# A graph kernel with the mixer's products ahead of the scatter in TensorE's step

### What is the reference?

```python
e_exp = jnp.exp(e - e_max[dst])
denom = jax.ops.segment_sum(e_exp, dst, num_segments=N)
msg = h[src] * (e_exp / (denom[dst] + 1e-16))[:, :, None]
out = jax.ops.segment_sum(msg, dst, num_segments=N)
...
x = x + _L0_gnn_ref(xn, edge_index, ...) + _L0_mix_ref(xn[None], ...)[0]
x = x + _L0_ffn_ref(_layernorm(x)[None], ...)[0]
...                      # the same for layer 1: _L1_gnn_ref, _L1_mix_ref, _L1_ffn_ref
```

### Which lines change?

In `edges_beside_mix`, in TensorE's list, the first three scatter products of a group move from ahead of `turn_hot` and the mixer's products to behind both. The fourth product stays last. No instruction is added or removed, and the other engines' lists are the same.

```diff
             for g in range(NG):
                 if g + 2 < NG:
                     edges.spread_dst(pe, g + 2)
-                edges.scatter(pe, g, range(3))
                 if g + 3 < NG:
                     edges.turn_hot(pe, g + 3)
                 mix.on_tensor(pe, g)
+                edges.scatter(pe, g, range(3))
                 edges.scatter(pe, g, [3])
```

### What does the profiler show before the change?

How to read it: one execution, slowest core, us unless ns; L and a number is a source line. 1 busy time by engine, 2 the same in 40 slices (tenths; PEclk the granted TensorE clock), 3 DMA queues, 4 the chain that set the end, 5 groups by cost and what they waited for, 6 DMA issues and landing times. The chain is left out here.

```text
span 2780.0 us, 34524 instructions
## 1 busy us (share of the span) xinstructions
PE 1888.4 (68%) x8587; PEld 1398.0 (50%) x8588; DVE 1480.2 (53%) x4156; ACT 579.2 (21%) x1454; POOL 1282.1 (46%) x1406
## 2 busy tenths in 40 slices
PE   0696777776644399999950596778877887045980
PEld 0464555555534366766640354656656665044660
DVE  4446887888783323333323345657667677534221
ACT  0431322322203011111101232122222221131220
POOL 0326777777751011111126533657667676212435
PEclk9997999999975599999985798789989998555555
DMA  2003333333413511111122113323223233124333
GB/s 78 29 27 96 105 99 101 105 99 99 108 45 97 207 31 34 34 32 32 34 66 59 39 47 90 88 79 95 78 79 94 79 98 90 48 75 133 93 83 93
DMA packets 120926, 215.27 MB, mean 77 GB/s; under 512 B 27471, under 2 KB 85191, under 8 KB 120558
## 3 DMA queue, kind: packets, MB, share of 16 engines
q0 software_dynamic: 55248, 139.51, 19.1%
q1 hardware_dynamic: 65566, 74.44, 8.5%
HBM read 179.21 MB, written 34.58 MB: 77 GB/s over the span
## 5 line engine op out<-in xcount | busy, mean ns | idle before, releaser
L721 POOL DMA_INDIRECT b_got<-source_rows,win_src x832 | 870.7, 1047 | 399.0 <-issue 225.5
L757 PE MATMUL b_ps_m<-b_got,b_hot 128*128 128x264 f32 (+1 forms) x1664 | 520.1, 442 | 278.6 <-DVE b_got L843 278.6
L757 PEld LDWEIGHTS b_ps_m<-b_got,b_hot 128*128 128x128 f32 x1664 | 323.1, 212 | 343.7 <-DVE b_got L843 298.3
L853 DVE TENSOR_TENSOR l_acc<-l_acc,b_ps_m 125x264 f32 (+1 forms) x832 | 350.5, 421 | 60.1 <-PE b_ps_m L757 51.1
L762 ACT CAST b_hot_t<-b_ps_t 128x512 bf16<-128x512 f32 x208 | 121.7, 585 | 780.0 <-PE b_ps_t L735 780.0
L843 DVE TENSOR_TENSOR b_got<-b_got 128x1024 f32<-128x1024 f32 x208 | 253.4, 1218 | 1.2 <-ACT b_got L766 1.2
L1890 POOL COPY x_idx<-f_token 128x1 int32 (+1 forms) x115 | 21.0, 182 | 421.4 <-PE x_ps_x L1948 321.7
L1956 PE MATMUL x_ps_h<-f_w,x_xt 128*128 x448 | 204.4, 599 | 0.6 <-ACT x_xt L2003 0.6
L1974 PE MATMUL x_ps_y<-f_w,x_ht 128*128 x896 | 202.8, 379 | 1.1 <-DVE x_ht L2027 1.1
L2034 DVE TENSOR_TENSOR x_y<-x_ps_y,f_b 128x256 f32<-128x256 f32 x56 | 23.7, 424 | 301.6 <-PE x_ps_y L1974 301.6
L1974 PEld LDWEIGHTS x_ps_y<-f_w,x_ht 128*128 128x128 f32 x896 | 165.9, 190 | 21.6 <-issue 1.3
(11 more groups left out here) (297 smaller groups left out, 3122.2 us busy)
## 6 DMA issues: line engine op xcount, KB each, us to landing
f_w<-in_L_ffn_W SPq DMA_DIRECT2D x16, 1024.0 KB, 12.6
results<-x_y SPq DMA_DIRECT2D x112, 128.0 KB, 1.7
b_got<-source_rows,win_src POOLq DMA_INDIRECT x832, 2.8
f_b<-in_L_ffn_b SPq DMA_DIRECT2D x1, 4096.0 KB, 21.2
normed_rows<-g_xs SPq DMA_DIRECT2D x10, 375.0 KB
source_rows<-p_row SPq DMA_DIRECT2D x25, 132.8 KB
source_rows<-p_row SPq DMA_DIRECT2D x25, 128.9 KB
x<-in_x SPq DMA_DIRECT2D x1, 3125.0 KB
```

What stands on the lines that cost most here:

```text
L721: pool.indirect_dma_start(out=self.got[:, r, j, :], out_offset=None, in_=self.rows, in_offset=bass.IndirectOffsetOnAxis(ap=src[:, j:j + 1] ...
L757: pe.matmul(self.ps_m[:, n % 3, 0:wide], self.hot[:, g % 5, j, :], self.got[:, g % self.ring, j, 0:wide], start=True, stop=True).then_inc( ...
L853: dve.tensor_tensor(at, at, self.ps_m[0:P, n % 3:n % 3 + 1, 0:D + self.heads], ALU.add).then_inc(self.added, 1)
```

### How fast was the old version?

| | before |
|---|---|
| median of 3 runs | 2770.87 us (2769.91 to 2777.19) |
| the profiled execution's time | 2781.77 us, span 2780.0 us |
| mean granted TensorE clock | 0.825 |
| TensorE matmul / weight load busy | 68% / 50% |
| VectorE busy | 53% |
| ScalarE busy | 21% |
| GpSimd busy | 46% |
| gathers of L721 (both layers) | 832, 870.7 us busy, mean 1047 ns; idle before them for issue 225.5 us, 0.27 us each |
| products of L757 (scatter) | 1664, 520.1 us busy; idle before them 278.6 us, ended by the weighing of L843 |
| weighing of L843 | 208, 253.4 us busy, mean 1218 ns |

### Faster or slower?

Faster: a run takes 2.6% less time than it did.

The changed kernel took 2703.7 us (2701.58 to 2705.27, 4 runs) against 2774.03 us of the kernel before on the same chip. The ratio is 0.9742, with a 95% interval of 0.9714 to 0.9769: faster by 70.3 us. The profiled execution took 2704.1 us.

The account below looks back on a forecast made before the run. It took GpSimd's gathers to bound layer 0 (0 to 5 us gain) and a loop through TensorE, VectorE and the weighing to bound layer 1; 2771 - 48 = about 2723 us, range 2675 to 2775.

Parts of the forecast that it names:

- GpSimd's gathers bound layer 0, so it gains 0 to 5 us: Layer 0: GpSimd's gathers are the limit, TensorE's idle time costs nothing, so filling it gives 0 to 5 us.
- Layer 1 runs in a loop and the change cuts it: Layer 1, 6.7 us a step against 5.6 in layer 0: transposes and mixer products no longer wait for the weighing.
- the loop's path: Layer 1: weighing behind VectorE's mixer pieces, these behind TensorE's previous product, that behind the previous scatter, that behind the previous weighing.
- 0.6 us of TensorE's wait comes back in some 80 steps, 48 us: Layer 1: of TensorE's 1.07 us wait a step, 0.6 us is regained in some 80 loaded steps, 48 us.
- the sum, 2723 us: Whole kernel: 2771 us less layer 1's 48 us gives about 2723 us, the likeliest time.
- GpSimd's pace bounds the gain at some 90 us: Layer 1: all of it at GpSimd's pace, 5.3 us a step, would give some 90 us and no more.
- The fourth scatter must wait for a first add, and that returns part of the gain: Layer 1: the fourth scatter's wait for a first add is no longer covered, returning part of the gain; no separate size.
- The strongest way to be slower: products that now hold up the scatters: Mixer products waiting for a bank or ScalarE delay scatters: 0.3 us in 104 steps, 31 us, about 2802 us; slower: 0.13.

### Why the forecast held, and what its reason missed

The main cause of the 70.3 us is that the transposes of the one-hot matrices no longer stand behind the scatters in TensorE's list. ScalarE's copy of them stands ahead of its mixer work, so before the change that work waited for the weighing by way of scatters and transposes. With the transposes alone moved, the kernel took 2702.56 us against 2768.07 us of the kernel before on the same chip, 65.5 us less. With TensorE's list untouched and ScalarE's list alone changed, so that its mixer work stands ahead of its copy of the transposes, it took 2713.41 us on that chip, 54.7 us less. The mixer's products, which give the change its name, added nothing that shows beside the transposes: the full change took 2703.7 us against 2774.03 us. Moved without the attention products they were worth some 10 us (2691.9 us on the chip of the 2702.56 us), for a cause that was not followed up.

- *GpSimd's gathers bound layer 0, so it gains 0 to 5 us.* Right: 4.6 us, between the layer's first weighing and its last, in one execution of each kernel.
- *Layer 1 runs in a loop and the change cuts it.* Right as to the loop, and the pace rose from 15 to 18 steps in 100 us in the middle of the layer. The step that failed is the loop's path: "these behind the product of TensorE's previous step, and that behind the previous scatter" ("these" are VectorE's mixer pieces, behind which the weighing stands). VectorE's 53.7 us of waiting for attention products (81.9 us over the layer) was read as the product being issued too late, and the transposes, though named among what the change frees, had no part in the loop. The trace shows a link that is missing there, ScalarE. In one slow step of the kernel before (9.43 us from weighing to weighing) the attention product itself waited 1.17 us for a bank that ScalarE empties, and ScalarE had sat 5.69 us in front of the transposes. In 8 of VectorE's 21 waits for attention the product had waited for such a bank, and VectorE waited 61.7 us more for ScalarE's copies directly. Leaving the attention products behind the scatters while all else moved gave 2691.9 us, no loss at all.
- *0.6 us of TensorE's wait comes back in some 80 steps, 48 us.* Too small. From its first weighing to its last, layer 1 became 73.1 us shorter over 103 steps, 0.71 us each. TensorE's wait for the weighing was not what was to be regained: with ScalarE's list alone changed it fell only from 117.1 to 93.6 us and the kernel still gained 54.7 us. So it is partly luck that the sum, 2723 us, came within 20 us of the measured 2703.7 us: it scales a wait that is not the cause.
- *GpSimd's pace bounds the gain at some 90 us.* Right in kind. Layer 1 took 563.4 us after the change, against 104 x 5.3 = 551 us of gathers with their issue, and VectorE's wait for gathered rows rose from 14.5 to 47.7 us. With a quarter of layer 1's gathers taken from GpSimd and fixed rows in their place, the changed kernel took 2667.57 us, and with the transposes alone ahead 2645.09 us, where the kernel before took 2775.38 us.
- *The fourth scatter must wait for a first add, and that returns part of the gain.* Hardly: 8.3 us of that wait within 400 us of layer 0, none listed in layer 1.
- *The strongest way to be slower: products that now hold up the scatters.* The mechanism is real, only too small to turn the sign. VectorE's wait for scatters in layer 1 rose from 42.0 to 82.5 us. With a quarter of GpSimd's gathers in layer 1 left out, moving the products as well as the transposes cost 22.5 us (2645.09 to 2667.57 us). With all gathers the two orders end within 2 us of each other (2702.56 and 2703.7 us, on different chips), so GpSimd's pace may hide the cost there.

What stays open is the share of TensorE's clock. Its mean granted clock over layer 1 rose from 0.89 to 0.96 (0.94 with the transposes alone moved, and 0.94 with ScalarE's two items swapped), and in the step of 9.43 us it was 0.51, nearly all of it at 0.50, the lower of its two levels (1.2 and 2.4 GHz). Taken step by step, from weighing to weighing, layer 1 of the kernel before has 67 steps at a granted clock of 1.00, 5.56 us in the mean, and 36 with a lower one, 7.34 us. After the change there are 91 steps of 5.44 us and 12 of 5.71 us. At 5.56 us all 103 steps would be 573 us, by this estimate 64 us less than the 636.5 us before. So most of the gain lies in steps in which the clock was down for a part: they became fewer and shorter. What a lower clock costs by itself shows in two steps near the start of layer 1, which have the same instructions in the same order in the kernel before (first row) and in the one with only ScalarE's items swapped (second row), since the swap has nothing to act on yet there (length; busy time and count of TensorE, its weight loads, VectorE, ScalarE and GpSimd; granted clock, DMA share, GB/s):

```profile
1734.60:1748.40 13.80, 9.35 (x40) 7.72 (x40) 8.24 (x25) 1.58 (x5) 10.71 (x11) 0.75 0.39 104
```

```profile
1732.50:1743.10 10.60, 6.67 (x40) 5.32 (x40) 8.35 (x25) 1.59 (x5) 8.16 (x9) 1.00 0.38 104
```

At 0.75 the two took 13.8 us, at 1.00 10.6 us. But with the new order the steps at a lower clock take 5.71 us in place of 7.34 us, which suggests that the order counts there too. No run changes the order and holds the clock, so the two shares of the gain are not separated.

### What carries over to other kernels?

When an engine waits for a product, look also at what the product waited for; a lightly used engine (ScalarE, 21% busy) can carry the loop, because a late item at the head of its list holds up everything behind it. Before moving heavy work, try the small item that the other engine's list is stuck on: here four transposes moved gave 65.5 us, and a swap of two items in ScalarE's list 54.7 us. And count the waits by who ends them before and after: next to the kernel with the transposes alone ahead, the products ahead took away VectorE's 36.5 us of waiting for attention in layer 1 and added 44.0 us of waiting for scatters (38.5 to 82.5 us).

The Trainium skill, "PSUM — Partial Sum Buffer", section "Engine vs sequencer instructions", says that the queues of ScalarE, VectorE and GpSimd are strict FIFO. The trace agrees: the mixer product that ended at 2026.63 us (2024.74 + 1.89) in the kernel before was copied by ScalarE only at 2030.99 us, right behind the copy of the transposes, for which ScalarE had sat idle for 3.48 us:

```profile
2024.74 1.89 PE L1405 MATMUL b_banks<-b_w,b_ht 128*125 128x256 f32 x8
...
2030.51 0.58 ACT L762 CAST b_hot_t<-b_ps_t 128x512 bf16<-128x512 f32 x1 [3.48 <-PE b_ps_t L735]
2030.99 0.38 ACT L1443 COPY b_y<-b_banks 125x256 f32<-125x256 f32 x1
```

### What did the hardware show that was not expected?

A gather of 128 rows takes GpSimd 0.953 us at the median in layer 1, and 0.30 us of issue follow before the next, but single ones took up to 2.25 us. With the mean of 1.043 us of the page after, four gathers and their issue are 5.4 us. After the change a step took 5.5 us in both layers (566.8 and 563.4 us over 103 steps), which is close to that pace. With every fourth gather of layer 1 left out and a plain transfer of fixed rows, started by SyncE, in its place, the gain over the kernel before on the same chip was 107.8 us in place of 70.3 us with the products ahead, and 130.3 us in place of 65.5 us with the transposes alone ahead.
